# Top-128 attention block: an overshooting first threshold step and a shorter repair

## The chip, the cores and the metric

The kernel runs on one core of one Trainium2 chip. The metric is the device time of one launch in microseconds (us), lower is better. The unchanged kernel was timed three times: 4539.95, 4543.67 and 4547.47 us, median 4543.67 us.

## The reference

Per image (2 of them, 512 channels, 48 x 48 = 2304 positions) the block computes attention with 8 heads of 64, keeps for each query only its 128 largest scores, and goes on with an output projection and two 1x1 convolutions with batch norm:

```
q, k, v = heads(conv1x1(x, Wq, bq)), heads(conv1x1(x, Wk, bk)), heads(conv1x1(x, Wv, bv))
scores = einsum('bhnd,bhmd->bhnm', q, k) * 64 ** -0.5
kth    = top_k(scores, 128)[0][..., -1:]
attn   = softmax(where(scores >= kth, scores, finfo.min))
o      = conv1x1(attn @ v, Wo, bo) + x
h1     = relu(batchnorm(conv1x1(o, W1, b1)))
out    = batchnorm(conv1x1(h1, W2, b2)) + o
```

`x` and the weights are normal draws from one fixed seed, so the scores of a row are 2304 draws from a bell curve whose mean and spread the kernel can work out beforehand. What the kernel does depends on these values in one place, told below.

## The kernel before, in words

There are five stages: `project`, `guess` (mean and deviation sigma of each row of scores), `attend`, `output_projection`, then `widen` and `narrow` for the two convolutions. The change lies in `attend` (L461 to L1162).

`attend` works on 96 units of 3 tiles of 128 query rows: 288 tiles, 36,864 rows in all. Each engine runs through windows `window(k)` written out by hand, 12 of them in a loop that runs 7 times, the rest unrolled. In window k, VectorE (DVE) moves the scores of unit k+1 out of PSUM (`keep_half`, L942), picks candidates for unit k-1 (`lower` L961, `largest` L969, `merge` L977, `judge` L996) and settles and masks unit k-2 (`take_verdict` L1101, `settle` L1107, `mask` L1120). ScalarE (ACT) counts tiles against thresholds (`count_tile`, L871) and does the exponentials of unit k-2. TensorE (PE) does all products. GpSimd (POOL) works out thresholds on 128 x 3 numbers. SyncE (SP) issues loads and stores. The engines are coupled by counting semaphores.

**The search.** For each row the kernel wants a threshold with about 120 scores above it (`AIM`, L446). The excess e is the count above the threshold less 120. Round 0 counts at mean + 1.625 sigma. `second_threshold` (L697) moves from there by e times `gain`, which is 0.5 sigma / 135. `third_threshold` (L709) interpolates between two end points, (threshold, excess). At first the ends are the stand-ins (first - 0.5 sigma, +129) and (first + 0.5 sigma, -129), and every count replaces the end of its own sign (`move_end`, L597). After the third count, the score wanted is number r = 8 - e among those below the threshold.

**The candidates.** `lower` pushes the scores above the threshold down. `largest` takes the 8 largest of each of four segments of 576 scores, `merge` the 16 largest of these 32. `judge` says a row is found when r lies in 1 to 16 (e from -8 to +7), and when the eighth of no segment (`hidden`, L1004) is larger than the score taken, since otherwise a segment could hold back a candidate.

**The repair.** PE sums the flags of 128 rows, and `settle` reads the smallest sum into a register and branches. If a row of the unit was not found, DVE alone runs `repair` (L1034): a next threshold by interpolation for the three tiles (`next_threshold`, L608, used where |e| > 7.6), and for each tile with a missing row a new count (L1055), `low` (L1060), and the 16 largest of all 2304 scores, by two MAX8 and a MATCH_REPLACE8 over the whole row (L1062 to L1066). `judge_again` (L1011) judges them. If a row is still missing, `search_all` (L1086) runs over all three tiles of the unit: 16 rounds of MAX8 and 15 of MATCH_REPLACE8 over 2304 scores for each tile. The masks of the unit, its PE work and the next steps of DVE stand behind all this.

On POOL each window runs `start_search(k+1)`, `third_threshold(k)`, `negate_maxima(k+1)`, `second_threshold(k+1)`, `place_ranks(k)` in this order (L746). On ACT the first tile of round 1 waits for `placed[1]`, which `second_threshold` signals, the first of round 2 for `placed[2]` (L907).

Of the kernel before, what the change touches and what calls it, by code (L numbers as in the profile page):

```python
# [9 lines left out]
ALU = mybir.AluOpType  # L10
ACT = mybir.ActivationFunctionType
AX = mybir.AxisListType

P = 128
# [8 lines left out]
UNIT = 3  # L23
# [419 lines left out]
CYCLE = 12  # L443
# [4 lines left out]
SEGMENTS = 4  # L448
SEGMENT = N // SEGMENTS
SPAN_COUNT = 129.0  # L450
FIRST_COUNT = 135.0
REACH = 7.6
NEAR = 0.14
BELOW_ALL = -3.0e38
MASKED = -16384.0
# [5 lines left out]
def attend(nc, t, first_t, span):  # L461
# [12 lines left out]
    with ctx:  # L474
# [24 lines left out]
        minus_one = sb("minus_one", [P, UNIT])  # L499
        minus_max = sb("minus_max", [P, UNIT])  # L500

        workplaces = [(sb(f"to_point{e}", [P, UNIT, 2, 2]), sb(f"side{e}", [P, UNIT, 2]), sb(f"width{e}", [P, UNIT, 2]),
                       sb(f"part{e}", [P, UNIT])) for e in range(2)]
        origin, gain = sb("origin", [P, UNIT, 2]), sb("gain", [P, UNIT])
        slope = sb("slope", [P, UNIT])
        far, move = sb("far", [P, UNIT]), sb("move", [P, UNIT])
        segment_top = sb("segment_top", [P, UNIT, SEGMENTS + 1, 8])
# [10 lines left out]
        allowed, deep = sb("allowed", [P, UNIT]), sb("deep", [P, UNIT])  # L518
        within = sb("within", [P, UNIT])
        best_again, rank_again, sure_again = sb("best_again", [P, DEPTH]), sb("rank_again", [P, 1]), sb("sure_again", [P, 1])  # L520
        off_again, hit_again = sb("off_again", [P, DEPTH]), sb("hit_again", [P, DEPTH])
        square_of_flags, flags_turned = sb("square_of_flags", [P, 32]), sb("flags_turned", [P, 32])
        quadrants, repaired = sb("quadrants", [1, 4]), sb("repaired", [1, 1], I32)
# [70 lines left out]
            h = u // UNITS_PER_HEAD  # L594
            return h if turn is None else turn * 2 + h

        def move_end(lanes, eng, a, workplace, point, excess):  # L597
            to_point, side, width, part = workplace
            lanes.tensor_tensor(to_point[:], point.unsqueeze(2).to_broadcast([P, UNIT, 2, 2]), ends[:, a], ALU.subtract)
            lanes.tensor_scalar(side[:, :, 0], excess, 0.0, None, ALU.is_gt)  # L600
            lanes.tensor_scalar(side[:, :, 1], excess, 0.0, None, ALU.is_le)
            eng.drain()
            lanes.tensor_tensor(to_point[:], to_point[:], side[:].unsqueeze(3).to_broadcast([P, UNIT, 2, 2]), ALU.mult)
            eng.drain()
            lanes.tensor_tensor(ends[:, a], ends[:, a], to_point[:], ALU.add)
            eng.drain()

        def next_threshold(lanes, eng, a, workplace, invert):  # L608


            to_point, side, width, part = workplace
            point, excess, low_end, high_end = now[:, a], now[:, a, :, 1], ends[:, a, :, 0], ends[:, a, :, 1]
            lanes.tensor_scalar(excess, count[:, a], -0.5, N / 2 - AIM, ALU.mult, ALU.add)
            eng.drain()
            move_end(lanes, eng, a, workplace, point, excess)
            lanes.tensor_tensor(width[:], low_end, high_end, ALU.subtract)
            eng.drain()
            invert(width[:, :, 1])
            lanes.tensor_tensor(part[:], low_end[:, :, 1], width[:, :, 0], ALU.mult)
            eng.drain()  # L620
            lanes.tensor_tensor(part[:], part[:], width[:, :, 1], ALU.mult)
            eng.drain()

        @block.sync
        def _(sp):
# [41 lines left out]

        @block.gpsimd
        def _(pool):
            nc.gpsimd.memset(slope[:], 1.0 / FIRST_COUNT)  # L670
            nc.gpsimd.memset(unit[:], 0.0).then_inc(pool_set, 1)
            pool.wait_ge(pool_set, 1)
            nc.gpsimd.affine_select(out=unit[:], in_=unit[:], compare_op=ALU.not_equal, fill=1.0, base=0,
# [6 lines left out]

            def start_search(u, turn):
                a = u % RING
                cols = bass.ds(u * UNIT if turn is None else turn * (CYCLE * UNIT) + u * UNIT, UNIT)
# [10 lines left out]
            def invert(x):  # L694
                nc.gpsimd.tensor_tensor(x, x, minus_one[:], ALU.pow)

            def second_threshold(u, turn):  # L697
                a = u % RING
                step = workplaces[0][3]
                pool.wait_ge(counted[0].sem, upto(counted[0], u, UNIT, UNIT - 1, turn))  # L700
                wait_apart(pool)
                nc.gpsimd.tensor_scalar(origin[:, :, 1], count[:, a], -0.5, N / 2 - AIM, ALU.mult, ALU.add)
                pool.drain()
                nc.gpsimd.tensor_tensor(step[:], origin[:, :, 1], gain[:], ALU.mult)
                pool.drain()
                nc.gpsimd.tensor_tensor(now[:, a, :, 0], origin[:, :, 0], step[:], ALU.add).then_inc(placed[1].sem, 1)
                move_end(nc.gpsimd, pool, a, workplaces[0], origin[:], origin[:, :, 1])

            def third_threshold(u, turn):  # L709
                a = u % RING  # L710
                pool.wait_ge(counted[1].sem, upto(counted[1], u, UNIT, UNIT - 1, turn))
                wait_apart(pool)
                next_threshold(nc.gpsimd, pool, a, workplaces[0], invert)
                nc.gpsimd.tensor_tensor(now[:, a, :, 0], ends[:, a, :, 0, 0], workplaces[0][3][:], ALU.subtract).then_inc(placed[2].sem, 1)

            def negate_maxima(u, turn):
                a = u % RING
# [208 lines left out]
        def _(dve):  # L926
# [84 lines left out]
            def judge_again(u, j):  # L1011
# [17 lines left out]
                nc.vector.tensor_tensor(here, here, sure_again[:], ALU.mult)  # L1029
                dve.drain()  # L1030
                nc.vector.scalar_tensor_tensor(here, kth[:, u % 2, j:j + 1], -0.25, here, ALU.is_gt, ALU.mult)
                dve.drain()

            def repair(u):  # L1034


                a = u % RING
                nc.vector.tensor_tensor(found, found, sure, ALU.mult)
                excess, point, low_end = now[:, a, :, 1], now[:, a, :, 0], ends[:, a, :, 0, 0]
# [67 lines left out]
            def settle(u, turn):  # L1107
# [1 line left out]
                wait_apart(dve)  # L1109
                rows_found = dve.value_load(all_verdict[0:1, UNIT:UNIT + 1], min_val=0, max_val=P)  # L1110
                with dve.If(rows_found < P):
                    repair(u)
# [589 lines left out]
```

## Time and profile before

| what | value |
|---|---|
| median of 3 runs | 4543.67 us |
| the profiled execution's own time | 4545.42 us |
| its span, first to last instruction | 4543.7 us |
| busy over the span: PE, DVE, ACT, POOL | 90%, 78%, 70%, 33% |
| `attend` | about 450 to 3480 us of the span |
| mean granted TensorE clock | 0.955 of full |

Busy shares over the whole span mix five stages with different limits. The change touches `attend` alone, so it is read from stretches of `attend`, from DVE's own order of time inside one window, and from what the other engines waited for.

### The profile page before, as it was taken

To read this page: it belongs to the slowest core of one execution; us is meant where nothing else is said; L and a number is where in the kernel's file an instruction comes from. 1 tells how busy PE (TensorE), PEld (TensorE's weight loads), DVE (VectorE), ACT (ScalarE), POOL (GpSimd) and SP (SyncE) were. 2 spreads that over 40 slices of the span, in tenths; PEclk is the share of its full clock that TensorE was granted. 3 is DMA by queue.
4 is the path that set the end of the run, shared out by engine and by line. 5 is a ranking of instruction groups with operands and counts; after the bars stand their busy time and mean duration, and the time that the engine had idled before them with its cause. 6 is when DMAs were issued, how large, how long until landed. Compare 5 with 4: busy or idle time off the path is not lost. (4 is left out here: it accounts for less than half of the span.)

```text
span 4543.7 us, 78374 instructions
## 1 busy us (share of the span) xinstructions
PE 4104.4 (90%) x22836; PEld 3136.3 (69%) x22836; DVE 3542.4 (78%) x6469; ACT 3164.8 (70%) x3382; POOL 1501.7 (33%) x3835
## 2 busy tenths in 40 slices
PE   8997699997979999999797999979995789998996
PEld 7884566665656666666565666656663778878996
DVE  5555799999989999999998999999994543335455
ACT  1220799997979999999797999979993234440002
POOL 0000355553535554554353555535550300000000
PEclk9998699998989999999898999989997889999998
DMA  5442112201111120211111202202101742325335
GB/s 179 160 149 73 44 28 49 50 27 43 29 44 40 40 50 27 50 47 30 43 37 35 50 27 51 47 22 50 29 22 50 218 121 108 115 90 189 94 95 177
DMA packets 253451, 321.43 MB, mean 71 GB/s; under 512 B 105936, under 2 KB 237360, under 8 KB 247792
## 3 DMA queue, kind: packets, MB, share of 16 engines
q1 hardware_dynamic: 241168, 286.83, 22.3%
q0 software_dynamic: 4832, 19.40, 1.3%
q10 hardware_dynamic: 6912, 9.44, 0.6%
q8 instruction: 164, 2.69, 0.3%
q14 instruction: 375, 3.07, 0.2%
HBM read 202.04 MB, written 113.54 MB: 69 GB/s over the span
## 5 line engine op out<-in xcount | busy, mean ns | idle before, releaser
L880 ACT ACTIVATE marks<-scores,now 128x2304 fp8e5<-128x2304 f32 x864 | 1915.0, 2216 | 63.0 <-DVE scores L950 51.3
L811 PE MATMUL ps_o<-probs,vals 128*65 128x384 f32 x3456 | 1272.2, 491 | 53.1 <-ACT probs L887 53.1
L777 PE MATMUL ps_s<-keys,q_rows 128*128 128x384 f32 x3456 | 798.1, 367 | 51.1 <-DVE scores L950 31.2
L950 DVE TENSOR_SCALAR_CACHE_REDUCE scores<-ps_s 128x1152 f32<-128x1152 f32 x576 | 774.3, 1344 | 88.0 <-PE ps_s L777 85.6
L790 PE MATMUL ps_t<-q_cols,keys 128*128 128x384 f32 x1728 | 790.6, 457 | 15.0 <-issue 15.0
L973 DVE MAX8 segment_top<-low 128x8 f32<-128x576 f32 x1152 | 785.5, 739 | 0.4
L966 DVE SCALAR_TENSOR_TENSOR low<-marks,scores 128x2304 f32<-128x2304 fp8e5 x288 | 735.1, 2553 | 20.5 <-issue 17.7
L811 PEld LDWEIGHTS ps_o<-probs,vals 128*65 128x65 f32 x3456 | 428.3, 137 | 422.2 <-issue 329.1
L887 ACT ACTIVATE probs<-ps_t 128x768 f32<-128x768 f32 x864 | 694.8, 804 | 34.7 <-PE ps_t L801 34.6
L777 PEld LDWEIGHTS ps_s<-keys,q_rows 128*128 128x128 f32 x3456 | 608.9, 195 | 94.4 <-issue 40.4
L793 PE MATMUL ps_t<-q_cols,keys_one 66*128 66x384 f32 x1728 | 587.9, 340 | 0.0
L800 PE MATMUL ps_t<-unit,marks 128*128 128x128 fp8e5 x3456 | 394.3, 223 | 145.3 <-DVE marks L1121 145.3
L800 PEld LDWEIGHTS ps_t<-unit,marks 128*128 128x128 fp8e5 x3456 | 234.7, 98 | 290.9 <-issue 290.9
L790 PEld LDWEIGHTS ps_t<-q_cols,keys 128*128 128x128 f32 x1728 | 331.6, 192 | 142.2 <-issue 141.6
L793 PEld LDWEIGHTS ps_t<-q_cols,keys_one 66*128 66x128 f32 x1728 | 331.1, 192 | 88.4 <-issue 0.3
L801 PE MATMUL ps_t<-minus_unit,steep_marks 128*128 128x128 bf16 x1728 | 337.0, 220 | 0.0
L893 ACT ACTIVATE steep_marks<-scores,steep_kth 128x2304 bf16<-128x2304 f32 x96 | 212.2, 2211 | 149.1 <-DVE steep_kth L1136 149.0
L1597 ACT ACTIVATE y<-ebank,bias 128x384 f32 x48 | 24.0, 582 | 397.9 <-PE ebank L1585 397.9
L1454 DVE BATCH_NORM_STATS2 stats<-h 128x6 f32<-128x512 f32 x144 | 96.9, 690 | 252.9 <-ACT h L1429 252.2
L1569 POOL DMA_DIRECT2D out<-y x16 | 8.6, 540 | 863.1 <-DVE y L1659 863.1
L1585 PE MATMUL ebank<-h_hi,w_hi 128*128 128x384 f32 x768 | 258.6, 337 | 23.3 <-DVE h_lo L1623 23.3
L1121 DVE TENSOR_SCALAR marks<-scores,kth 128x2304 fp8e5<-128x2304 f32 x192 | 262.0, 1402 | 0.0
(254 smaller groups left out, 6883.5 us busy)
## 6 DMA issues: line engine op xcount, KB each, us to landing
scratch_h<-h SPq DMA_DIRECT2D x16, 2304.0 KB, 7.6
h_raw<-scratch_h SPq DMA_DIRECT2D x192, 192.0 KB, 2.4
q_rows<-scratch_q_hi SPq DMA_DIRECT2D x192, 96.0 KB, 2.4
q_rows<-scratch_q_lo SPq DMA_DIRECT2D x192, 96.0 KB, 2.5
q_cols<-scratch_q_hi SPq DMA_DIRECT2D x192, 96.0 KB, 2.4
x_raw<-in_x POOLq DMA_DIRECT2D x12, 768.0 KB, 5.3
scratch_q_hi<-part_hi SPq DMA_DIRECT2D x48, 192.0 KB, 1.9
scratch_q_lo<-part_lo SPq DMA_DIRECT2D x48, 192.0 KB, 1.9
```

The source lines that it names most:

```text
L777: last = nc.tensor.matmul(ps_s[:, c, 0:UQ], q_rows[:, u % 2, part, j * P:(j + 1) * P], keys[:, u // UNITS_PER_HEAD % 2, (h * 3 + c) * UQ:( ...
L790: nc.tensor.matmul(bank[:, c, 0:UQ], keys[:, head, chunks[c]], q_cols[:, u % 2, 0], start=True, stop=False)
L793: nc.tensor.matmul(bank[:, c, 0:UQ], keys_one[:, head, chunks[c]], q_cols[0:D + 2, u % 2, 1], start=False, stop=False)
L800: nc.tensor.matmul(bank[:, c, j * P:(j + 1) * P], marks[:, u % RING * UNIT + j, chunks[c]], unit8[:], start=False, stop=False)
L801: last = nc.tensor.matmul(bank[:, c, NEAR_TILES * P:UQ], steep_marks[:, u % 2, chunks[c]], minus_unit[:], start=False, stop=True)
L811: last = nc.tensor.matmul(ps_o[0:D + 1, 0:UQ], vals[:, head, 2 * p + c], probs[:, (u * CHUNK_PAIRS + p) % 2, c], start=p == 0 and c == 0, ...
L880: nc.scalar.activation(marks[:, u % RING * UNIT + j], kept_scores(u, j), ACT.Sign, bias=now[:, u % RING, j, 0:1], scale=-1.0, accum_out=co ...
L887: nc.scalar.activation(probs[:, n], ps_t[n][:, :, 0:UQ], ACT.Exp, scale=1.0 / RANGE).then_inc(exped.sem, 1)
L950: nc.vector.tensor_scalar(kept_scores(u, j)[:, h * (N // 2):(h + 1) * (N // 2)].rearrange("p (c x) -> p c x", c=3), ps_s[:, :, 0:UQ], 1.0, ...
L966: nc.vector.scalar_tensor_tensor(low[:], marks[:, u % RING * UNIT + j], 0.0, kept_scores(u, j), ALU.min, ALU.add).then_inc(own.sem, own.one())
L973: last = nc.vector.max(segment_top[:, j, s], low[:, s * SEGMENT:(s + 1) * SEGMENT])
L1121: nc.vector.tensor_scalar(marks[:, u % RING * UNIT + j], kept_scores(u, j), kth[:, u % 2, j:j + 1], MASKED, ALU.is_lt, ALU.mult, saturate= ...
```

## The change

It does four things. (1) `gain` is now 0.5 sigma / 129, and `second_threshold` aims 2 counts beyond the aim on the far side of it: at e = -2 when coming from e > 0, at e = +2 otherwise. POOL does this with two more operations after `start_search` has signalled, and two more ahead of the signal of `second_threshold`. (2) `repair` moves a threshold by its excess times 0.5 sigma / 129, for rows with |e| > 3.5 instead of 7.6, without end points. (3) The 16 candidates of a repair come from the 8 largest of each of four segments, and `judge_again` also asks that no segment's eighth is larger than the score taken. (4) `next_threshold` and the second set of work tiles are gone. `third_threshold` has the same operations as before, written out. `search_all` is as it was.

```diff
-FIRST_COUNT = 135.0
-REACH = 7.6
+OVERSHOOT = 2.0
+REACH = 3.5
...
-            nc.gpsimd.memset(slope[:], 1.0 / FIRST_COUNT)
+            nc.gpsimd.memset(slope[:], 1.0 / SPAN_COUNT)
...
                 nc.gpsimd.tensor_copy(now[:, a, :, 0], first_t[:, cols]).then_inc(placed[0].sem, 1)
+                pool.drain()
+                nc.gpsimd.tensor_scalar(back[:], gain[:], -OVERSHOOT, None, ALU.mult)
+                pool.drain()
+                nc.gpsimd.tensor_tensor(back[:], origin[:, :, 0], back[:], ALU.add)
...
-                nc.gpsimd.tensor_tensor(step[:], origin[:, :, 1], gain[:], ALU.mult)
-                pool.drain()
-                nc.gpsimd.tensor_tensor(now[:, a, :, 0], origin[:, :, 0], step[:], ALU.add).then_inc(placed[1].sem, 1)
-                move_end(nc.gpsimd, pool, a, workplaces[0], origin[:], origin[:, :, 1])
+                nc.gpsimd.tensor_scalar(beyond[:], origin[:, :, 1], 0.0, 2 * OVERSHOOT, ALU.is_gt, ALU.mult)
+                pool.drain()
+                nc.gpsimd.tensor_tensor(beyond[:], beyond[:], origin[:, :, 1], ALU.add)
+                pool.drain()
+                nc.gpsimd.tensor_tensor(part[:], beyond[:], gain[:], ALU.mult)
+                pool.drain()
+                nc.gpsimd.tensor_tensor(now[:, a, :, 0], back[:], part[:], ALU.add).then_inc(placed[1].sem, 1)
+                move_end(a, origin[:], origin[:, :, 1])
...
                 nc.vector.scalar_tensor_tensor(here, kth[:, u % 2, j:j + 1], -0.25, here, ALU.is_gt, ALU.mult)
+                nc.vector.tensor_tensor(hidden_again[:], hidden_again[:], kth[:, u % 2, j:j + 1], ALU.is_le)
+                dve.drain()
+                nc.vector.tensor_tensor(here, here, hidden_again[:], ALU.mult)
                 dve.drain()
...
-                next_threshold(nc.vector, dve, a, workplaces[1], lambda x: nc.vector.reciprocal(x, x))
+                nc.vector.tensor_scalar(excess, count[:, a], -0.5, N / 2 - AIM, ALU.mult, ALU.add)
+                dve.drain()
                 nc.vector.tensor_tensor(far[:], excess, excess, ALU.mult)
-                nc.vector.tensor_tensor(move[:], low_end, point, ALU.subtract)
-                dve.drain()
-                nc.vector.tensor_scalar(far[:], far[:], REACH * REACH, None, ALU.is_gt)
-                nc.vector.tensor_tensor(move[:], move[:], workplaces[1][3][:], ALU.subtract)
-                dve.drain()
-                nc.vector.tensor_tensor(move[:], move[:], far[:], ALU.mult)
-                dve.drain()
-                nc.vector.tensor_tensor(point, point, move[:], ALU.add)
+                nc.vector.tensor_tensor(move[:], excess, span[:, cols], ALU.mult)
+                dve.drain()
+                nc.vector.scalar_tensor_tensor(move[:], far[:], REACH * REACH, move[:], ALU.is_gt, ALU.mult)
+                dve.drain()
+                nc.vector.scalar_tensor_tensor(point, move[:], 1.0 / SPAN_COUNT, point, ALU.mult, ALU.add)
                 dve.drain()
...
-                        nc.vector.max(best_again[:, 0:8], low[:])
+                        for s in range(SEGMENTS):
+                            nc.vector.max(top_again[:, s], low[:, s * SEGMENT:(s + 1) * SEGMENT])
                         dve.drain()
-                        nc.vector.match_replace(low[:], best_again[:, 0:8], low[:], BELOW_ALL)
+                        flat = top_again[:].rearrange("p s e -> p (s e)")
+                        nc.vector.max(best_again[:, 0:8], flat)
+                        nc.vector.tensor_reduce(hidden_again[:], top_again[:, :, 7], axis=AX.X, op=ALU.max)
                         dve.drain()
-                        nc.vector.max(best_again[:, 8:DEPTH], low[:])
+                        nc.vector.match_replace(rest[:, j], best_again[:, 0:8], flat, BELOW_ALL)
+                        dve.drain()
+                        nc.vector.max(best_again[:, 8:DEPTH], rest[:, j])
                         dve.drain()
                         judge_again(u, j)
```

## Rows read from the trace of the kernel before

**Rows 1.** The page: busy time of the engines over the span.

```profile
PE 4104.4 (90%) x22836; PEld 3136.3 (69%) x22836; DVE 3542.4 (78%) x6469; ACT 3164.8 (70%) x3382; POOL 1501.7 (33%) x3835
```

**Rows 2.** Busy time by stretch: all of `attend`, a repair, a window without one.

```profile
core 0: us, PE busy (x) PEld busy (x) DVE busy (x) ACT busy (x) POOL busy (x), PEclk, DMA share, GB/s
450.00:3480.00 3030.00, 2782.87 (x15955) 1949.86 (x15954) 2832.89 (x5076) 2798.59 (x2875) 1423.85 (x3737) 0.96 0.15 38
1092.00:1118.00 26.00, 4.33 (x18) 2.56 (x16) 19.39 (x49) 2.66 (x4) 1.85 (x13) 0.65 0.04 12
561.00:592.00 31.00, 30.35 (x182) 21.13 (x180) 29.59 (x54) 30.89 (x32) 16.83 (x44) 1.00 0.10 27
```

**Rows 3.** DVE's order of time: start and length of the settling in neighbouring windows.

```profile
561.83 0.12 DVE L1136 TENSOR_SCALAR steep_kth<-kth 128x1 f32<-128x1 f32 x1
...
591.24 0.12 DVE L1136 TENSOR_SCALAR steep_kth<-kth 128x1 f32<-128x1 f32 x1
```

**Rows 4.** DVE's groups of instructions: line, tiles, shapes, count, busy us, mean ns.

```profile
L973 DVE MAX8 segment_top<-low 128x8 f32<-128x576 f32 x1152 | 785.5, 739 | 0.4
...
L1121 DVE TENSOR_SCALAR marks<-scores,kth 128x2304 fp8e5<-128x2304 f32 x192 | 262.0, 1402 | 0.0
...
L994 DVE MAX8 best<-rest 128x8 f32<-128x32 f32 x288 | 49.9, 193 | 2.7 <-DVE best L994 2.5 <-issue 0.2
...
L1055 DVE TENSOR_SCALAR_CACHE_REDUCE marks<-scores,now 128x2304 fp8e5<-128x2304 f32 x6 | 15.7, 2612 | 13.5 <-issue 13.5
...
L1062 DVE MAX8 best_again<-low 128x8 f32<-128x2304 f32 x6 | 15.4, 2560 | 0.4
...
L1064 DVE MATCH_REPLACE8 low<-best_again,low 128x2304 f32<-128x2304 f32 x6 | 15.3, 2543 | 0.0
```

**Rows 5.** Who waited for DVE's settling in `attend`: us in total, times, longest.

```profile
ACT steep_marks L893 <- DVE steep_kth L1136: 149.0, 9, 25.1
```

```profile
PE ps_t L800 <- DVE marks L1121: 145.3, 7, 23.8
```

**Rows 6.** DVE's order of time in the first repair.

```profile
1092.24 0.13 DVE L1038 TENSOR_TENSOR verdict<-verdict 128x3 f32<-128x3 f32 x1
...
1092.94 0.17 DVE L603 TENSOR_TENSOR to_point<-to_point,side 128x12 f32<-128x12 f32 x1
1093.19 0.17 DVE L605 TENSOR_TENSOR ends<-ends,to_point 128x12 f32<-128x12 f32 x1
...
1095.15 0.16 DVE L1049 TENSOR_TENSOR now<-now,move 128x3 f32<-128x3 f32 x1
1097.41 2.61 DVE L1055 TENSOR_SCALAR_CACHE_REDUCE marks<-scores,now 128x2304 fp8e5<-128x2304 f32 x1 [2.11 <-issue]
...
1102.81 2.56 DVE L1062 MAX8 best_again<-low 128x8 f32<-128x2304 f32 x1
...
1110.77 0.15 DVE L1015 TENSOR_SCALAR rank_again<-count 128x1 f32<-128x1 f32 x1
...
1117.14 0.15 DVE L1136 TENSOR_SCALAR steep_kth<-kth 128x1 f32<-128x1 f32 x1 [1.38 <-issue]
```

**Rows 7.** POOL's order of time in the tightest kind of `second_threshold`.

```profile
616.15 0.96 POOL L702 TENSOR_SCALAR origin<-count 128x3 f32<-128x3 f32 x1 [3.51 <-ACT marks L880]
617.26 0.19 POOL L704 TENSOR_TENSOR part<-origin,gain 128x3 f32<-128x3 f32 x1 [0.15 <-issue]
617.59 0.19 POOL L706 TENSOR_TENSOR now<-origin,part 128x3 f32<-128x3 f32 x1
```

**Rows 8.** ACT's first count of round 1 behind it, and DVE's operation beside it.

```profile
619.48 2.21 ACT L880 ACTIVATE marks<-scores,now 128x2304 fp8e5<-128x2304 f32 x1
```

```profile
614.49 2.56 DVE L966 SCALAR_TENSOR_TENSOR low<-marks,scores 128x2304 f32<-128x2304 fp8e5 x1
```

**Rows 9.** What POOL waited for ahead of `third_threshold`: us in total, times, longest.

```profile
POOL now L613 <- ACT marks L880: 394.9, 95, 30.8
```

More of the change, by code:

```diff
@@ L500, in attend @@
         minus_max = sb("minus_max", [P, UNIT])
-        workplaces = [(sb(f"to_point{e}", [P, UNIT, 2, 2]), sb(f"side{e}", [P, UNIT, 2]), sb(f"width{e}", [P, UNIT, 2]),
-                       sb(f"part{e}", [P, UNIT])) for e in range(2)]
+        to_point, side = sb("to_point", [P, UNIT, 2, 2]), sb("side", [P, UNIT, 2])
+        width, part = sb("width", [P, UNIT, 2]), sb("part", [P, UNIT])
         origin, gain = sb("origin", [P, UNIT, 2]), sb("gain", [P, UNIT])
+        back, beyond = sb("back", [P, UNIT]), sb("beyond", [P, UNIT])
         slope = sb("slope", [P, UNIT])
@@ L520, in attend @@
         best_again, rank_again, sure_again = sb("best_again", [P, DEPTH]), sb("rank_again", [P, 1]), sb("sure_again", [P, 1])
+        top_again, hidden_again = sb("top_again", [P, SEGMENTS, 8]), sb("hidden_again", [P, 1])
         off_again, hit_again = sb("off_again", [P, DEPTH]), sb("hit_again", [P, DEPTH])
@@ L595, in head_of, with unit_columns @@
             return h if turn is None else turn * 2 + h
[L597 to L622, printed above, removed]
+        def unit_columns(u, turn):
+            return bass.ds(u * UNIT if turn is None else turn * (CYCLE * UNIT) + u * UNIT, UNIT)
         @block.sync
@@ L682, in start_search @@
                 a = u % RING
-                cols = bass.ds(u * UNIT if turn is None else turn * (CYCLE * UNIT) + u * UNIT, UNIT)
+                cols = unit_columns(u, turn)
                 pool.wait_ge(masked.sem, upto(masked, u - RING, NEAR_TILES, NEAR_TILES - 1, turn))
@@ L692, in start_search, with move_end @@
                 nc.gpsimd.tensor_copy(now[:, a, :, 0], first_t[:, cols]).then_inc(placed[0].sem, 1)
-            def invert(x):
-                nc.gpsimd.tensor_tensor(x, x, minus_one[:], ALU.pow)
+                pool.drain()
+                nc.gpsimd.tensor_scalar(back[:], gain[:], -OVERSHOOT, None, ALU.mult)
+                pool.drain()
+                nc.gpsimd.tensor_tensor(back[:], origin[:, :, 0], back[:], ALU.add)
+            def move_end(a, point, excess):
+                nc.gpsimd.tensor_tensor(to_point[:], point.unsqueeze(2).to_broadcast([P, UNIT, 2, 2]), ends[:, a], ALU.subtract)
+                nc.gpsimd.tensor_scalar(side[:, :, 0], excess, 0.0, None, ALU.is_gt)
+                nc.gpsimd.tensor_scalar(side[:, :, 1], excess, 0.0, None, ALU.is_le)
+                pool.drain()
+                nc.gpsimd.tensor_tensor(to_point[:], to_point[:], side[:].unsqueeze(3).to_broadcast([P, UNIT, 2, 2]), ALU.mult)
+                pool.drain()
+                nc.gpsimd.tensor_tensor(ends[:, a], ends[:, a], to_point[:], ALU.add)
+                pool.drain()
             def second_threshold(u, turn):
                 a = u % RING
-                step = workplaces[0][3]
                 pool.wait_ge(counted[0].sem, upto(counted[0], u, UNIT, UNIT - 1, turn))
@@ L703, in second_threshold @@
                 pool.drain()
-                nc.gpsimd.tensor_tensor(step[:], origin[:, :, 1], gain[:], ALU.mult)
+                nc.gpsimd.tensor_scalar(beyond[:], origin[:, :, 1], 0.0, 2 * OVERSHOOT, ALU.is_gt, ALU.mult)
                 pool.drain()
-                nc.gpsimd.tensor_tensor(now[:, a, :, 0], origin[:, :, 0], step[:], ALU.add).then_inc(placed[1].sem, 1)
-                move_end(nc.gpsimd, pool, a, workplaces[0], origin[:], origin[:, :, 1])
+                nc.gpsimd.tensor_tensor(beyond[:], beyond[:], origin[:, :, 1], ALU.add)
+                pool.drain()
+                nc.gpsimd.tensor_tensor(part[:], beyond[:], gain[:], ALU.mult)
+                pool.drain()
+                nc.gpsimd.tensor_tensor(now[:, a, :, 0], back[:], part[:], ALU.add).then_inc(placed[1].sem, 1)
+                move_end(a, origin[:], origin[:, :, 1])
             def third_threshold(u, turn):
                 a = u % RING
+                excess, low_end, high_end = now[:, a, :, 1], ends[:, a, :, 0], ends[:, a, :, 1]
                 pool.wait_ge(counted[1].sem, upto(counted[1], u, UNIT, UNIT - 1, turn))
                 wait_apart(pool)
-                next_threshold(nc.gpsimd, pool, a, workplaces[0], invert)
-                nc.gpsimd.tensor_tensor(now[:, a, :, 0], ends[:, a, :, 0, 0], workplaces[0][3][:], ALU.subtract).then_inc(placed[2].sem, 1)
+                nc.gpsimd.tensor_scalar(excess, count[:, a], -0.5, N / 2 - AIM, ALU.mult, ALU.add)
+                pool.drain()
+                move_end(a, now[:, a], excess)
+                nc.gpsimd.tensor_tensor(width[:], low_end, high_end, ALU.subtract)
+                pool.drain()
+                nc.gpsimd.tensor_tensor(width[:, :, 1], width[:, :, 1], minus_one[:], ALU.pow)
+                nc.gpsimd.tensor_tensor(part[:], low_end[:, :, 1], width[:, :, 0], ALU.mult)
+                pool.drain()
+                nc.gpsimd.tensor_tensor(part[:], part[:], width[:, :, 1], ALU.mult)
+                pool.drain()
+                nc.gpsimd.tensor_tensor(now[:, a, :, 0], low_end[:, :, 0], part[:], ALU.subtract).then_inc(placed[2].sem, 1)
             def negate_maxima(u, turn):
@@ L1031, in judge_again, with repair @@
                 nc.vector.scalar_tensor_tensor(here, kth[:, u % 2, j:j + 1], -0.25, here, ALU.is_gt, ALU.mult)
+                nc.vector.tensor_tensor(hidden_again[:], hidden_again[:], kth[:, u % 2, j:j + 1], ALU.is_le)
                 dve.drain()
-            def repair(u):
+                nc.vector.tensor_tensor(here, here, hidden_again[:], ALU.mult)
+                dve.drain()
+            def repair(u, turn):
                 a = u % RING
+                cols = unit_columns(u, turn)
+                point, excess = now[:, a, :, 0], now[:, a, :, 1]
                 nc.vector.tensor_tensor(found, found, sure, ALU.mult)
-                excess, point, low_end = now[:, a, :, 1], now[:, a, :, 0], ends[:, a, :, 0, 0]
-                next_threshold(nc.vector, dve, a, workplaces[1], lambda x: nc.vector.reciprocal(x, x))
+                nc.vector.tensor_scalar(excess, count[:, a], -0.5, N / 2 - AIM, ALU.mult, ALU.add)
+                dve.drain()
                 nc.vector.tensor_tensor(far[:], excess, excess, ALU.mult)
-                nc.vector.tensor_tensor(move[:], low_end, point, ALU.subtract)
+                nc.vector.tensor_tensor(move[:], excess, span[:, cols], ALU.mult)
                 dve.drain()
-                nc.vector.tensor_scalar(far[:], far[:], REACH * REACH, None, ALU.is_gt)
-                nc.vector.tensor_tensor(move[:], move[:], workplaces[1][3][:], ALU.subtract)
+                nc.vector.scalar_tensor_tensor(move[:], far[:], REACH * REACH, move[:], ALU.is_gt, ALU.mult)
                 dve.drain()
-                nc.vector.tensor_tensor(move[:], move[:], far[:], ALU.mult)
-                dve.drain()
-                nc.vector.tensor_tensor(point, point, move[:], ALU.add)
+                nc.vector.scalar_tensor_tensor(point, move[:], 1.0 / SPAN_COUNT, point, ALU.mult, ALU.add)
                 dve.drain()
@@ L1111, in settle @@
                 with dve.If(rows_found < P):
-                    repair(u)
+                    repair(u, turn)
                     tile_rows_found = dve.value_load(repaired[0:1, 0:1], min_val=0, max_val=UNIT)
```

## The prediction

> **What bounds the kernel now.** I read the page first and found no single busy engine over the span [rows 1], so I read `attend` by itself. In its 3030 us PE, DVE and ACT are each busy for about 2800 us [rows 2]. A window without a repair shows why: in 31 us DVE is busy for 29.6 and ACT for 30.9. One window follows the other after 591.24 - 561.83 = 29.4 us [rows 3]. The reader should see that DVE and ACT both fill the window, so that whatever DVE does alone lengthens the kernel by its whole length. A repair is that kind of work. In the 26 us around the first one DVE is busy for 19.4 us, ACT for 2.7 and PE for 4.3 [rows 2].
>
> How many repairs are there, and what do they cost? The new count at L1055 ran 6 times [rows 4], so 6 of 288 tiles are repaired, one in each of 6 units, and no group shows a line of `search_all`. The first repair goes from 1092.24 to 1117.14 us, 24.9 us [rows 6]. Six of these are 149.4 us. ACT waited 149.0 us for the settling of DVE, and PE 145.3 us for the masks [rows 5]. So the repairs cost 149 us of the span, 3.3%, and nothing covers them.
>
> **The price of one repair after the change.** Each step comes from the first repair [rows 6].
> - Threshold: before, 1092.24 to 1095.31 us, 3.07 us for eleven groups of small operations, each group ended by a drain. Two groups in a row start 1093.19 - 1092.94 = 0.25 us apart. After it there are four groups, two of them with two operations: about 1.0 us. Saved: 2.05 us.
> - Branch and new count: unchanged, with the 2.11 us gap ahead of L1055.
> - Candidates: before, 1102.81 to 1110.77, 7.96 us, three passes over 2304 scores of 2.56, 2.54 and 2.56 us. After: four MAX8 over 576 at 0.74 us or a little less, since they overlap, 2.75 us; then MAX8 and a reduction over 32, MATCH_REPLACE8 over 32 with its load, MAX8 over 32, each 0.2 to 0.3 us with its drain [rows 4], 0.85 us. Together 3.6 us. Saved: 4.35 us.
> - `judge_again`: one operation beside another and one more group, 0.3 us lost.
>
> Sum: 24.9 - 2.05 - 4.35 + 0.3 = 18.8 us. Six repairs at this price would give back 6 x 6.1 = 37 us.
>
> **The price of `search_all`.** It ran in no launch that the trace shows, so this is a bound from the passes of a repair. A tile needs a copy of 2304 scores (1.4 us, by the nearest pass L1121), 15 rounds of MAX8 and MATCH_REPLACE8 at 2.56 + 2.54 us and 0.25 us of load and drains, 80.3 us, and a last MAX8 of 2.6: 84.5 us, so 254 us for three tiles [rows 4]. The loop's own branches are not in the trace: 0 from below, and from above 1 us for each of 45 rounds (the branches of a repair took 1.38 to 2.11 us [rows 6]), 300 us. I take 254, since all 16 rounds sit in few instructions. Add the repair that comes first: one unit costs 18.8 + 254 = 273 us.
>
> **The work on POOL.** `second_threshold` gets two more groups of 0.33 us (617.59 - 617.26 [rows 7]), 0.67 us ahead of its signal. In the tightest windows it ends at 617.78 and ACT starts its first count of round 1 at 619.48 [rows 7, 8], 1.70 us later. In no window behind the third is the room smaller. The wait stays covered, cost 0. Without that cover 0.67 us would come 96 times, 64 us. Behind it `place_ranks` starts later, and who waits for that is `judge`, a window later. `start_search` gets 0.7 us after its signal; then POOL waits for ACT anyway, 394.9 us in 95 times, 4.2 us each [rows 9]. `third_threshold` is unchanged, and no queue of SP's and no DMA is touched.
> L702 took 0.96 us here and ended with DVE's L966, at 614.49 + 2.56 = 617.05 us [rows 7, 8]: POOL stood still while that operation ran. The Trainium skill, SBUF — State Buffer, section "SBUF: two separate sides", says that GpSimd and VectorE share a pair of ports as an exclusive lock, which a VectorE operation with two SBUF inputs takes against a GpSimd operation that reads. By that rule longer POOL work can run into a lock that it escaped before; the price of that is a rival below.
>
> **How many repairs are left.** The trace gives the total of 6. The rest I estimate from the reference and the kernel's constants. A row has 2304 p = 120 scores above 1.625 sigma (p = 0.052), with a density f of 2304 x 0.1065 = 245 to the sigma. Mean and spread are those of the row itself, so the first excess has the variance 2304 [p(1-p) - 0.1065² (1 + 1.625²/2)] = 53, a deviation of 7.3. Moving a threshold over m expected scores gives m with a Poisson deviation of sqrt(m). Between two counted ends it is binomial. I summed over all whole numbers for the three rounds, with 257 to the sigma (about the kernel's own 129 to the half sigma), and split the missing rows among 36,864 in three kinds:
> - **far**: e above 7 or below -8. Before 2.2, after 1.1. Coming up short leaves the stand-in as the other end; going 2 beyond more often leaves two counted ends. For a first e of 20, a second e of +12 or more comes in 0.6% of rows before and 0.1% after.
> - **clumped, |e| above 3.5**: a segment holds 8 or more of the r - 1 = 7 - e scores ahead of the one wanted. The chance is 0.5% at e = -4, 1.1% at -5, 2.3% at -6. Before 2.1, after 1.9.
> - **clumped, |e| below 3.5**: the same at e = -1, -2, -3, with chances 4 x (1/4)^8 = 0.006%, 0.043%, 0.17%, and about 7090, 2390 and 700 rows. Before 2.4, after 0.43 + 1.02 + 1.16 = 2.6.
>
> The sum before is 6.7, and the trace has 6. The first two kinds are moved by the new repair to near e = 0, where they are found. Together they fall from 4.2 to 3.0, by a factor of 0.71. **The third kind is the danger.** The new repair does not move such a row (3.5), looks at the same four segments, and asks the same question of their eighths. It must fail again, and `search_all` follows. The old repair looked at whole rows and found it.
>
> **The forecast.** No row of the third kind is there in this draw, and the six of before are of the first two kinds: 6 x 0.71 = 4.3, so 4 repairs at 18.8 us. Against the profiled execution's own 4545.4 us (1.7 above the median of the runs): 4545.4 - 149.0 + 4 x 18.8 = 4471.6 us. Of the 74 us, 50 come from two repairs fewer at the old price, and 24 from four that are cheaper by 6.1. One repair more or less is 18.8 us. From 1 to 6 repairs it is 4415 to 4509 us, this case's own range.
>
> Why it is the likeliest: the model by itself gives this class 2.6 rows after the change and a chance of exp(-2.6) = 7% to be empty. But its split is checked by nothing: a total of 6 has a chance of 0.155 at a mean of 6.7 and of 0.11 at 4.2, the mean if the third kind did not occur, so the trace hardly tells the two apart. The kind is a tail of a tail, and rests on keys that fall into segments independently. I give each reading half. Then it is empty with 0.5 + 0.5 x 0.07 = 0.53, of which I leave 0.50 to the forecast.
>
> **The rivals.**
> - **Full search (slower), 0.37.** One unit or more holds a row of the third kind. It decides as soon as there is one: at one 4471.6 + 273 = 4745 us, at two 5017, at three 5290. For: nothing in `repair` after the change can help such a row, and the model expects 2.6. Against: nothing in the trace shows that the kind occurs. Chances 0.14 for one, 0.12 for two, 0.11 for three and more.
> - **The count does not fall, 0.06.** Seven to nine repairs, none with a full search: 4545.4 - 149.0 + 7 x 18.8 = 4528 to 4566 us. The thresholds of all rows differ, so six others can be missing. Half of it ends below 4536.
> - **The change does not do what it says, 0.04.** The overshoot shifts nothing and the six repairs stay, shorter or not: 4509 to 4545 us.
> - **POOL comes late, 0.03.** The 0.67 us push the last operation of `second_threshold` under DVE's masks, whose two take 2.8 us [rows 4]: 0.67 + 2.8 - 1.70 = 1.8 us in each of 96 windows, 170 us, 4642 us with the four repairs, slower. Against it: the masks of that window start near 591.24 + 29.4 = 620.6 us, and the longer work ends at 618.5.
>
> **How the numbers follow.** This kernel's measurement can tell about 0.2%, 9 us, from no change. Faster by more: 0.50, and 0.03 and 0.03 of the second and third rivals, 0.56. Within it: 0.04. Slower: 0.37 and 0.03, 0.40. The range runs from 4415, one repair left, to 5025, two full searches: 0.50 less 0.03, 0.14, two thirds of 0.12, and 0.13 of the small rivals make 0.82. Cases of both signs hold much of the chance, so the likeliest one's own range, 4415 to 4509, counts beside it.
>
> **What would show each step.** The count of the new count-again operation in `repair` is the number of tiles repaired: 4 expected, 6 or more speaks for the second and third rivals. Start of the verdict operation to the steep threshold: 18.8 us against 24.9, with the candidates in 3.6. ACT's wait for the settling should be 75 us instead of 149.0. ACT must not wait for POOL's second threshold, and windows without a repair must stay near 29.4 us. Any instruction on a line of `search_all`, with ACT waiting for some 250 us at a time, proves the forecast wrong and the first rival right.

## The result and the profile after

The changed kernel takes 4759.41 us (median of 4 runs, 4755.5 to 4761.81) against 4545.57 us: ratio 1.0471, 95% interval 1.0455 to 1.0486. It is slower, as the first rival said with 4745 us for one full search, and not faster as the forecast said.

The page, busy time over the span and two of the 40-slice lines (tenths of busy time, tenths of the full TensorE clock):

```profile
PE 4105.2 (86%) x22836; PEld 3136.5 (66%) x22836; DVE 3742.9 (79%) x6547; ACT 3166.1 (67%) x3382; POOL 1607.1 (34%) x4219
...
PE   8996799998999950099999899998989679998996
...
PEclk9997799999999985599999899999999889998998
```

PE and ACT did the work of before [rows 1]. DVE has 200 us more, and PE's line has a hole of two slices and a half that was not there. DVE's groups name it (line, tiles, shapes, count, busy us, mean ns, idle before):

```profile
L1101 DVE MAX8 best_again<-low 128x8 f32<-128x2304 f32 x45 | 115.2, 2561 | 14.7 <-issue 14.4
L1103 DVE MATCH_REPLACE8 low<-best_again,low 128x2304 f32<-128x2304 f32 x45 | 114.5, 2543 | 0.0
...
L1067 DVE MAX8 top_again<-low 128x8 f32<-128x576 f32 x20 | 13.7, 748 | 0.4
...
L1059 DVE TENSOR_SCALAR_CACHE_REDUCE marks<-scores,now 128x2304 fp8e5<-128x2304 f32 x5 | 13.1, 2612 | 11.4 <-issue 11.4
...
L1098 DVE COPY low<-scores 128x2304 f32<-128x2304 f32 x3 | 4.1, 1360 | 0.9 <-issue 0.8
```

L1059 is the count of a repair: 5 now, 6 before [rows 4]. L1098, L1101 and L1103 are `search_all`: 3 tiles of 15 rounds, so one unit was searched in full, which happened to no unit before. Who waited in `attend` (us in total, times, longest):

```profile
ACT steep_marks L895 <- DVE steep_kth L1145: 363.8, 11, 282.0
...
ACT marks L882 <- POOL now L698: 3.1, 3, 1.9
```

```profile
PE ps_t L802 <- DVE marks L1130: 358.9, 6, 282.4
```

ACT's wait for the settling rose from 149.0 to 363.8 us [rows 5], by 214.8, and the median rose by 213.8. The whole loss stands in this wait, and 282.0 us of it is one wait. DVE's order of time there (start, length):

```profile
1736.36 0.13 DVE L1045 TENSOR_TENSOR verdict<-verdict 128x3 f32<-128x3 f32 x1
...
1737.24 0.17 DVE L1053 SCALAR_TENSOR_TENSOR now<-move,now 128x3 f32<-128x3 f32 x1
1739.46 2.61 DVE L1059 TENSOR_SCALAR_CACHE_REDUCE marks<-scores,now 128x2304 fp8e5<-128x2304 f32 x1 [2.05 <-issue]
...
1744.85 2.74 DVE L1067 MAX8 top_again<-low 128x8 f32<-128x576 f32 x4
...
1748.59 0.15 DVE L1017 TENSOR_SCALAR rank_again<-count 128x1 f32<-128x1 f32 x1
...
1754.13 0.14 DVE L1092 TENSOR_REDUCE repaired<-quadrants 1x1 int32<-1x4 f32 x1
1755.06 1.36 DVE L1098 COPY low<-scores 128x2304 f32<-128x2304 f32 x1 [0.78 <-issue]
1756.58 2.56 DVE L1101 MAX8 best_again<-low 128x8 f32<-128x2304 f32 x1 [0.16 <-issue]
1759.21 0.09 DVE L1103 MATCH_VALUE_LOAD low<-best_again,low 128x8 f32 x1
1759.29 2.54 DVE L1103 MATCH_REPLACE8 low<-best_again,low 128x2304 f32<-128x2304 f32 x1
1762.17 2.56 DVE L1101 MAX8 best_again<-low 128x8 f32<-128x2304 f32 x1 [0.34 <-issue]
...
2019.88 0.15 DVE L1145 TENSOR_SCALAR steep_kth<-kth 128x1 f32<-128x1 f32 x1 [0.31 <-issue]
```

The repair ends at about 1754.3, DVE branches into `search_all`, and the settling comes at 2019.88: 283.5 us for this unit, 265.6 of them the full search. Between these two marks nothing else moves, as the windows show (PE, PEld, DVE, ACT, POOL busy; PEclk):

```profile
1760.00:2015.00 255.00, 0.00 (x0) 0.00 (x0) 236.47 (x139) 0.00 (x0) 0.00 (x0) 0.50 0.00 0
2020.00:2050.00 30.00, 26.78 (x146) 19.34 (x147) 27.26 (x49) 27.08 (x28) 6.43 (x24) 0.84 0.07 18
1500.00:1530.00 30.00, 29.45 (x171) 20.40 (x170) 29.17 (x52) 29.92 (x31) 17.36 (x44) 1.00 0.12 33
```

Counting the settlings ahead of each repair numbers the units. Before, units 19, 26, 56, 62, 81 and 94 were repaired. After the change they are 21, 40, 62, 83 and 89, and unit 40 is the one searched.

### The profile page after: what moved, and what is told of

Same layout as the page of the kernel before. It is cut to its first block and busy times, and to the rows that moved or that the text cites. A ratio compares the mean times of both kernels' runs of the same rounds, so it can differ in the third digit from the quotient of the medians.

```text
span 4758.0 us, 79341 instructions
## 1 busy us (share of the span) xinstructions
PE 4105.2 (86%) x22836; PEld 3136.5 (66%) x22836; DVE 3742.9 (79%) x6547; ACT 3166.1 (67%) x3382; POOL 1607.1 (34%) x4219
## 5 line engine op out<-in xcount | busy, mean ns | idle before, releaser
L968 DVE SCALAR_TENSOR_TENSOR low<-marks,scores 128x2304 f32<-128x2304 fp8e5 x288 | 735.0, 2552 | 27.9 <-issue 25.3
L895 ACT ACTIVATE steep_marks<-scores,steep_kth 128x2304 bf16<-128x2304 f32 x96 | 212.3, 2212 | 363.8 <-DVE steep_kth L1145 363.8
L1594 PE MATMUL ebank<-h_hi,w_hi 128*128 128x384 f32 x768 | 258.2, 336 | 22.4 <-DVE h_lo L1632 22.4
```

The costliest lines, as they stand in the source:

```text
L968: nc.vector.scalar_tensor_tensor(low[:], marks[:, u % RING * UNIT + j], 0.0, kept_scores(u, j), ALU.min, ALU.add).then_inc(own.sem, own.one())
L1594: last = nc.tensor.matmul(bank, w[:, k, out], a[:, k % 4], start=k == 0 and q == 0, stop=k == K2 - 1 and q == 2)
```

## The experiments

Two theories could explain unit 40. **A**: its missing row is clumped in one segment at |e| below 3.5 (one segment holds eight or more of the scores ahead of the one wanted), so the new repair leaves it and asks the same question again. **B**: the move by the known slope throws a row out of the 16 places that it held. Each diff is against the changed kernel unless it says otherwise.

**e1, candidates of a repair from whole rows again.**

```diff
-nc.vector.tensor_tensor(hidden_again[:], hidden_again[:], kth[:, u % 2, j:j + 1], ALU.is_le)
-dve.drain()
-nc.vector.tensor_tensor(here, here, hidden_again[:], ALU.mult)
...
-for s in range(SEGMENTS):
-    nc.vector.max(top_again[:, s], low[:, s * SEGMENT:(s + 1) * SEGMENT])
+nc.vector.max(best_again[:, 0:8], low[:])
...
+nc.vector.match_replace(low[:], best_again[:, 0:8], low[:], BELOW_ALL)
...
+nc.vector.max(best_again[:, 8:DEPTH], low[:])
```

> The changed kernel, but a repair takes its 16 candidates from whole rows again (two MAX8 and a MATCH_REPLACE8 over 2304 scores) and does not ask for the segments' eighths. Theory A (the row that starts the full search is clumped in one segment and lies within 3.5 counts of the aim, so the new repair cannot help it): 5 repairs at 24.9 - 2.05 = 22.9 us, no full search, 4545.4 - 149.0 + 5 x 22.9 = 4511 us. Theory B (the move by the known slope throws a row out of the 16 places): the full search stays, about 4780 us.

Measured: 4774.75 us, ratio 1.0504 (1.0488 to 1.052). DVE's group of full-search rounds is still there:

```profile
L1093 DVE MAX8 best_again<-low 128x8 f32<-128x2304 f32 x45 | 115.2, 2561 | 14.7 <-issue 14.4
```

Unit 40 is searched for 287 us, the others cost 22.4 to 22.9 us. Theory A alone falls: whole rows find every clumped row, and unit 40 still has one missing.

**e2 and e5, REACH 2.5 and 1.5** (one constant changed in each; the diff is that of e2).

```diff
-REACH = 3.5
+REACH = 2.5
```

> The changed kernel with REACH 2.5 in place of 3.5. Theory A with the row at e = -3: no full search, 5 repairs at 18.7 us, 4545.4 - 149.0 + 93.5 = 4490 us. Theory A with the row at e = -2 or -1, and theory B: the full search stays, 4760 us.

> The changed kernel with REACH 1.5. Theory A with the row at e = -2 or -3: no full search, 5 repairs at 18.7 us, 4490 us. Theory A with the row at e = -1, and theory B: 4760 us.

Measured, in one run each: 5023.3 and 5021.02 us. Not one search less but one more, units 40 and 83, in both:

```profile
L1101 DVE MAX8 best_again<-low 128x8 f32<-128x2304 f32 x90 | 230.5, 2561 | 29.3 <-issue 28.8
```

Moving more rows did harm, which neither outcome written down had. It speaks for B: the rows with |e| = 3 in unit 83 were at rest and found at REACH 3.5. Two readings are open for unit 83: a moved row left the 16 places, or it stayed in them and came to lie at an e where one segment holds eight of the scores ahead of the one wanted. In both the move is the cause, and no run tells them apart, since none has REACH 2.5 with whole rows.

**e3 and e4, the first step alone, and its work on POOL alone.** Both are the kernel before with the four added POOL operations; e4 has `FIRST_COUNT = 135.0` and `OVERSHOOT = 0.0` in place of the two constants shown.

```diff
-FIRST_COUNT = 135.0
+FIRST_COUNT = 129.0
+OVERSHOOT = 2.0
...
+nc.gpsimd.tensor_scalar(beyond[:], origin[:, :, 1], 0.0, 2 * OVERSHOOT, ALU.is_gt, ALU.mult)
+pool.drain()
+nc.gpsimd.tensor_tensor(beyond[:], beyond[:], origin[:, :, 1], ALU.add)
...
```

> The kernel before with the first part of the change alone (gain by 129, two counts beyond the aim, the added work on POOL), and the old repair. Both theories: the same thresholds as in the changed kernel, so 5 repairs, at the old 24.8 us and with no full search: 4545.4 - 149.0 + 124 = 4520 us. If the added work on POOL costs anything in each window, it is more than that by up to 64 us.

> The kernel before with the added operations of POOL, but no overshoot and the old gain, so the thresholds are as before: 6 repairs. If the added work is covered, no change beyond 0.2%, 4536 to 4554 us; ACT's room behind the second threshold falls from 1.70 to about 1 us. If the cover is gone in each window, up to 64 us more, 4609 us.

Measured: e3 4519.24 us, ratio 0.9944 (0.9929 to 0.996), repairs in units 21, 40, 62, 83 and 89 at 24.3 to 24.8 us and no search. e4 4544.0 us, ratio 1.0001 (0.9992 to 1.001). So the first step is a gain of its own, one repair fewer on these inputs, and its work on POOL costs nothing that the runs can tell (the interval ends at 0.1%). It is not covered everywhere, though. Each time the loop of 12 windows turns back, DVE's `low` starts late, behind a gap of some 3 us. In e4 it then runs beside the longer POOL work, one POOL operation takes 2.46 us where it takes 0.20 in the changed kernel, and ACT waits for the second threshold:

```profile
938.91 2.56 DVE L976 SCALAR_TENSOR_TENSOR low<-marks,scores 128x2304 f32<-128x2304 fp8e5 x1 [3.00 <-issue]
939.06 2.46 POOL L714 TENSOR_TENSOR part<-beyond,gain 128x3 f32<-128x3 f32 x1
...
942.53 2.22 ACT L890 ACTIVATE marks<-scores,now 128x2304 fp8e5<-128x2304 f32 x1 [1.16 <-POOL now L716]
```

This happens 6 times each in e4, e3 and e1, for 1.05 to 1.36 us each, and not once in the changed kernel. It is the mechanism of the prediction's last rival, with `low` in the place of the masks and in 6 windows instead of 96. In the kernel before ACT was itself late at this place, behind a gap that no wait explains, and its count started no earlier than in e4 (4.76 us after POOL's first operation of the second threshold, against 4.59), so nothing is lost:

```profile
941.82 2.22 ACT L880 ACTIVATE marks<-scores,now 128x2304 fp8e5<-128x2304 f32 x1 [1.32 <-issue]
```

Unit 40 is repaired by the old repair. Its thresholds are those of the changed kernel, so what changed its fate is the repair.

**e6, the old first step with the new repair.**

```diff
-OVERSHOOT = 2.0
+OVERSHOOT = 0.0
-nc.gpsimd.memset(slope[:], 1.0 / SPAN_COUNT)
+nc.gpsimd.memset(slope[:], 1.0 / 135.0)
```

> The changed kernel with the old first step (gain by 135, no overshoot) and the new repair: the second and third parts of the change alone. Six repairs as in the kernel before. Theory A lets the six rows of before be clumped near the aim too, 2.2 of the 6 by the estimate: each unit of that kind costs 284 us in place of 18.7. None: 4509 us, one: 4774, two: 5040, three: 5305. Theory B gives a full search only by bad luck of a moved row: 4509 us most likely.

Measured, in one run: 5308.89 us, three full searches, units 19, 56 and 81; the groups of rounds and of repairs:

```profile
L1101 DVE MAX8 best_again<-low 128x8 f32<-128x2304 f32 x135 | 345.7, 2561 | 47.5 <-issue 46.6
...
L1059 DVE TENSOR_SCALAR_CACHE_REDUCE marks<-scores,now 128x2304 fp8e5<-128x2304 f32 x6 | 15.7, 2612 | 13.5 <-issue 13.5
```

The same six units as in the kernel before are repaired, and three of them are beyond the new repair. That fits A's 5305 us, and shows that the fault is in the repair, not in the overshoot.

**e7, nearly every row of the unit moves, to 122 above the threshold.**

```diff
-REACH = 3.5
+REACH = 0.5
+REPAIR_SHIFT = 2.0
...
-nc.vector.tensor_scalar(excess, count[:, a], -0.5, N / 2 - AIM, ALU.mult, ALU.add)
+nc.vector.tensor_scalar(excess, count[:, a], -0.5, N / 2 - AIM - REPAIR_SHIFT, ALU.mult, ALU.add)
```

> The changed kernel with REACH 0.5 and a repair that aims at 122 scores above the threshold instead of 120, so that every row of the unit moves and the score wanted is about the sixth below, which no segment of eight can hide. Theory A: no full search, 5 repairs at 18.7 us, 4490 us, faster than the kernel before by 1.2%. Theory B: moving more rows throws out more of them, 4760 us or worse.

Measured: 5550.34 us, ratio 1.2217 (1.22 to 1.2234). Four of five units are searched:

```profile
L1102 DVE MAX8 best_again<-low 128x8 f32<-128x2304 f32 x180 | 461.0, 2561 | 58.8 <-issue 57.6
```

A repair that moves nearly every row by the slope loses more of them, though each is moved by a few counts only. Which part of the edit does it is not shown: more rows move, a row with e below 0 moves two counts further, and the new aim lies two counts nearer to e = +7, the end of the 16 places. This was meant as a better kernel and is the worst of all.

**e8 and e9, REACH 4.5 with whole rows and with segments** (e8 against e1, e9 against the changed kernel).

```diff
-REACH = 3.5
+REACH = 4.5
```

> Theory A alone has fallen with e1 and e2. Theory B now: unit 40 holds a row at |e| = 4 (it moves at REACH 3.5 and rests at 7.6) that the move by the known slope throws out of the 16 places, because the search has left it beside a thick or thin stretch of scores. This is e1 (candidates from whole rows) with REACH 4.5. Theory B with the row at 4: no full search, 5 repairs at 22.6 us, 4545.4 - 149.0 + 113 = 4509 us. If the thrown row has |e| of 5 to 7, the full search of unit 40 stays, 4775 us.

> The changed kernel with REACH 4.5, candidates from four segments: it differs from e8 in the candidates alone. Theory B alone: no full search, 4490 us. If theory A holds beside B, a clumped row that no longer moves starts a full search that e8 lacks: in unit 40 when its missing row is clumped within 4.5 counts (then REACH 3.5 fails there for two reasons), and in units 21 and 89 when their rows are clumped at e = -4. One such unit: 4755 us, two: 5020, three: 5285.

Measured: e8 4509.79 us, ratio 0.9925 (0.9909 to 0.9942), five repairs at 22.4 to 22.9 us and no search. e9, in one run, 5288.42 us, units 21, 40 and 89 searched. What ACT waited for in e9:

```profile
ACT steep_marks L895 <- DVE steep_kth L1145: 893.6, 11, 282.0
```

From e1 to e8 only REACH changed, and unit 40 is healed: the thrown row has |e| = 4. From e8 to e9 only the candidates changed, and unit 40 is searched again: it also holds a clumped row. With segments, units 21 and 89 are searched too: they hold clumped rows at e = -4, which REACH 3.5 moves and 4.5 does not.

**e10 and e12, half the length of the move, at REACH 2.5 and at 3.5** (e12 has the second part of the diff alone).

```diff
-REACH = 3.5
+REACH = 2.5
...
-nc.vector.scalar_tensor_tensor(point, move[:], 1.0 / SPAN_COUNT, point, ALU.mult, ALU.add)
+nc.vector.scalar_tensor_tensor(point, move[:], 0.5 / SPAN_COUNT, point, ALU.mult, ALU.add)
```

> The changed kernel with REACH 2.5 and half the length of the move. Theory B: a row at |e| = 4 is carried 2 counts' worth of the slope instead of 4 and stays in the 16 places, a clumped row at e = -3 or below still moves away from its clump, and in unit 83, where REACH 2.5 brought a full search, the row at 3 that was moved is carried half as far. So no full search, 5 repairs at 18.7 us: 4490 us, 1.2% faster than before. If the length of the move is not the cause, units 40 and 83 are searched as in e2, 5020 us.

> The changed kernel with half the length of the move and nothing else: REACH stays 3.5. It tells what row of unit 40 is missing to begin with. One row at e = -4, clumped, that the full move then throws (theory B alone explains unit 40 in e1, e2, e8 and e9): the half move is enough, no full search, 5 repairs at 18.7 us, 4490 us. A clumped row at e = -3 that rests at REACH 3.5, beside another row at 4 that is thrown (theories A and B together): the full search of unit 40 stays although nothing is thrown any more, 4760 us.

Measured: e10 4495.04 us, ratio 0.989 (0.9874 to 0.9907), five repairs at 18.5 to 18.9 us, no search. e12 4757.92 us, ratio 1.0469 (1.0451 to 1.0486), unit 40 searched. ACT's wait in e10 and in e12:

```profile
ACT steep_marks L895 <- DVE steep_kth L1145: 99.9, 11, 19.7
```

```profile
ACT steep_marks L895 <- DVE steep_kth L1145: 362.7, 11, 282.0
```

From e2 to e10 only the length changed, and both searches went: the length of the move is the cause, and in unit 40, where e1 looked at whole rows, it throws a row out of the 16 places. That is B. From e10 to e12 only REACH changed, and unit 40's search came back: a row there with |e| = 3 must be moved. It is missing at rest, and at e = +3 only four scores lie ahead of the one wanted, too few to fill a segment's eight, so it is a clumped row with e = -3. So A and B both hold in unit 40, and curing either alone saves nothing. In e1 B kept the search alive and in e12 A did. That is why e1 seemed to refute A. That the two fell in one unit is luck: in two units they would have cost two searches.

**e11, interpolation between the counted ends for all rows, with segments** (against e3).

```diff
-REACH = 7.6
+REACH = 0.5
...
-nc.vector.max(best_again[:, 0:8], low[:])
+for s in range(SEGMENTS):
+    nc.vector.max(top_again[:, s], low[:, s * SEGMENT:(s + 1) * SEGMENT])
...
+nc.vector.tensor_tensor(here, here, hidden_again[:], ALU.mult)
...
```

> The kernel before with the overshooting first step, the old interpolation between the counted ends in the repair but for all rows with |e| above 0.5, and the candidates from four segments with the question after the eighths. Theory B in its full form (the known slope fails because it ignores the ends that the search has counted): no row is carried past a counted end, so none is thrown, and clumped rows move too: no full search, 5 repairs at 24.8 - 4.0 = 20.8 us, 4545.4 - 149.0 + 104 = 4500 us. If any move of many rows throws some, full searches as in e7, 266 us each.

Measured: 4502.18 us, ratio 0.9907 (0.9891 to 0.9924), repairs at 20.5 to 20.9 us, no search. The run to set beside it is e5: the same aim and the same candidates, with rows moved by the slope from |e| = 2 on, and two searches. e11 moves those rows and the ones with |e| = 1 too, and loses none. So the ends that the search has counted do here what the slope at its full length did not. They cost 1.5 to 2.4 us a repair over e10.

**e13, e6 with whole rows.**

```diff
-OVERSHOOT = 2.0
+OVERSHOOT = 0.0
-nc.gpsimd.memset(slope[:], 1.0 / SPAN_COUNT)
+nc.gpsimd.memset(slope[:], 1.0 / 135.0)
... (and the whole edit of e1)
```

> e6 (old first step, new move of the repair) with candidates from whole rows and no question after the eighths. e6 had full searches in units 19, 56 and 81. If these hold clumped rows near the aim (theory A, of which the prediction expected 2.4 with the old first step), whole rows find them all: no full search, 6 repairs at 22.6 us, 4545.4 - 149.0 + 136 = 4532 us. Each unit whose row is thrown by the move instead (theory B) keeps its full search: 4797 us for one, 5062 for two, 5327 for three.

Measured, in one run: 4529.74 us, no search, six repairs. So no row was thrown out of the 16 places there, and all three searches of e6 were for rows that the whole row shows and the segments hide. That these rows were clumped near the aim from the start, and not carried by the move to where a segment hides them, is the likelier reading by the prediction's own chances of a clump, and is not shown for each unit.

## Why the prediction was wrong

- **What bounds the kernel**: right. The loss of 213.8 us is the growth of one wait, 214.8.
- **The price of a repair**: 18.8 us forecast, 18.5 to 18.9 in the four repairs without a search. The new count starts at 1739.46 after 1.0 us of threshold work, and the candidates take 1744.85 to 1748.59, 3.7 us (3.6 forecast).
- **The work on POOL**: it cost nothing that could be measured, as forecast, but it was not covered in every window (e4 above). In the changed kernel itself the loop's late `low` starts after the second threshold is out, and ACT waits for that threshold in the first windows alone, 3.1 us in 3 waits against 1.1 us in 1. In the tightest kind of window the threshold now ends at 677.73, 0.91 us ahead of ACT, where it was 1.70 [rows 7, 8] and 1.03 was forecast:

```profile
675.31 0.96 POOL L690 TENSOR_SCALAR origin<-count 128x3 f32<-128x3 f32 x1 [3.51 <-ACT marks L882]
...
677.53 0.20 POOL L698 TENSOR_TENSOR now<-back,part 128x3 f32<-128x3 f32 x1
```

```profile
678.64 2.21 ACT L882 ACTIVATE marks<-scores,now 128x2304 fp8e5<-128x2304 f32 x1
```

- **The overshoot**: a repair fewer (5 for 6, where 4.3 was forecast by the factor 0.71; with the clumped rows near the aim the model's own totals were 6.7 and 5.6). One repair on one draw of inputs does not show the factor.
- **The choice of the forecast, the step that failed.** It read: "No row of the third kind is there in this draw, and the six of before are of the first two kinds". Three of the six behaved as the third kind does (e6 against e13), where the model had 2.4. After the change there was one (e12 against e10), where it had 2.6. The model agrees within its scatter, and I gave half the weight to a reading in which the kind did not occur, because the total of 6 did not contradict it. Nothing spoke for that reading either. Taken as it stood, the model put 93% on the full search.
- **A second step that left something out**: "The first two kinds are moved by the new repair to near e = 0, where they are found". That held in the other four units, but I had looked at missing rows alone, though a repair moves every row of the tile beyond REACH, found or not. In unit 40 a row with |e| = 4 was thrown out, and that alone would have started the search (e1). The first rival has the right time, then, with one of the two causes. Why a few counts' worth of slope carry a row past the 16 places is argued, not measured: a row that is still off after two counts is one whose scores are unevenly spread just there, so the average slope is wrong for it above all.
- **The first rival's price**: 273 us for a searched unit, measured 283.5. The full search is 265.6 against 254: a round starts every 5.59 us (1756.58 to 1762.17) where 5.35 was summed, since the loop's branch adds a gap of 0.34 us. It lies between the two bounds given. With four repairs at 18.7 us and this unit: 4545.4 - 149.0 + 74.9 + 283.5 = 4754.8 us, and the profiled run took 4759.7. The remaining 4.9 us are not broken down. One thing that grew is the gaps at the loop's turn, ahead of the operation that is L966 before and L968 after, from 17.7 to 25.3 us in total, which is more than what is left:

```profile
DVE low L966 <- issue: 17.7, 6, 3.1
```

```profile
DVE low L968 <- issue: 25.3, 7, 4.2
```

## What to carry to other kernels

A branch that costs 266 us and runs never before the change is priced by the chance of entering it, not by its absence from the trace. Ask of each case that the fast path used to rescue whether the new one still can, and whether it can disturb those that were fine. When a model agrees with the one number the trace can give, use all of the model, and not the half that suits. The changed parts were good one by one: the overshoot with a shortened move and REACH 2.5 (e10) runs 1.1% faster than the kernel before, on these inputs. Its margin is thin, since the length of the move was chosen after seeing which rows fail. e11, 0.2% behind it, moves each row between counted ends; whether it holds better on other inputs is not shown.

## What the runs showed of the hardware

In the 30 us behind the search TensorE ran at a mean granted clock of 0.84, where it had 1.00 in a window at full work. Before that it had waited for 282 us, with 0.50 recorded (its 1.2 GHz level against 2.4). But a short repair leaves the same mark. Behind the one of unit 21, 18.5 us long, the clock was 0.85:

```profile
1170.50:1200.50 30.00, 26.82 (x150) 19.46 (x151) 27.77 (x49) 27.18 (x28) 6.38 (x26) 0.85 0.07 18
```

The window behind the search took 31.2 us and the one behind this repair 30.6, and behind the three searches of e6 it was 29.7 to 30.7, where 29.4 is common. So a long stall is not seen to cost more in the window behind it than a short one. How much of the extra is the clock is not separated, since DVE and ACT are busy for 27 of these 30 us too.

In a loop of two long VectorE instructions the first starts 0.34 us after the last has ended, against 0.07 us between the two (1756.58 + 2.56 to 1759.21). The Trainium skill, Advanced Engine Details and Errata, section "Control Flow Timing", gives about 0.11 us for a compare-and-branch. The loop's gap is more than twice that, and no run here times the branch by itself. The gap ahead of the new count of a repair, with one to three loads of a value into a register and the branches on them, is 1.7 to 2.9 us in all kernels measured; load and branch are not told apart.
